# Masking the scores instead of the running maxima, and weight work moved ahead of the gate scan

### Which function is being tuned?

```python
q = layernorm(x)
ig, fg = concat(q, ctx, ctx) @ igate + b_i, concat(q, ctx, ctx) @ fgate + b_f   # one column per head
cs = cumsum(log_sigmoid(fg))
log_D = where(tril, cs[s] - cs[t] + ig[t], -inf)        # per head
m = max(log_D, axis=t)
C = (q_h @ ctx_h.T / 8) * exp(log_D - m)
n = maximum(abs(sum(C)), exp(-m))
h = C / (n + 1e-6) @ ctx_h
x = x + scale * layernorm(h per head)
x = x + ffn(layernorm(x))    # weights to 4 bits per block of 32, activations to 16 bits, each by its tensor's maximum
```

### What was edited?

GpSimd no longer fills the broadcast maxima in each step. Instead it fills the masked places of the stored scores with zero, all 32 blocks in one pass that stands in its program after the last normalisation of the first stage. The exponentials read the maxima as loaded, and the product limits them to 1 as it multiplies. The floor's square, two instructions of VectorE, becomes one of ScalarE; the order of VectorE's small instructions in a step changes. The maximum over the weights and the first piece's transposes move in front of the last gates, the first two splits in front of and behind the scan; the scan reads PSUM without a copy. ScalarE loads one table set for exp and log at its start, and the absolute value ahead of them is taken by VectorE.

```diff
-            sp.wait_ge(m_floor, 1)
...
+            for n in range(BATCH):
+                for half in range(HALVES):
+                    block = scores_of(n, half * NH * SEQ, NH * (SEQ, P)[half]).rearrange("p (q s) -> p q s", q=NH)[:, :, 0:P]
+                    pool.wait_ge(scores_evac, n * 2 + (half + 1))
+                    pool.affine_select(out=block, in_=block, compare_op=ALU.is_ge, fill=0.0, base=0,
+                                       pattern=[[0, NH], [1, P]], channel_multiplier=-1).then_inc(masked, 1)
...
-            def masks(n, v):
-
-                s = v % 2
-                loads = (n // 2 + 1) * 16 if isinstance(n, int) else max_count(v)
-                pool.wait_ge(max_loaded[s], loads)
-                apart(pool, loads)
-                pool.affine_select(out=max_hi[s], in_=max_bc[s][:, :, P:SEQ], compare_op=ALU.is_ge, fill=NEVER, base=0,
-                                   pattern=[[0, NH], [1, P]], channel_multiplier=-1)
-                pool.affine_select(out=max_bc[s][:, :, 0:P], in_=max_bc[s][:, :, 0:P], compare_op=ALU.is_ge, fill=NEVER,
-                                   base=0, pattern=[[0, NH], [1, P]], channel_multiplier=-1).then_inc(masked, 1)
...
-                lagging(masks, 0, b, u)
...
+            act.preload_act_table_set("natural_log_exp_and_others")
...
-                act.activation(w_tmp[r % 2], bank[7 - 7 * (r % 2)][:, :], ACT.Copy, scale=col(WMUL)).then_inc(w_sc, 1)
-
-
-            act.wait_ge(m_fz, 1)
-            act.activation(fabs, fz, ACT.Abs).then_inc(m_softplus_step, 1)
+                act.activation(w_tmp[r % 2], bank[r % 2][:, :], ACT.Copy, scale=col(WMUL)).then_inc(w_sc, 1)
+
+
+            act.wait_ge(w_fac, 1)
+            scale_weights(0)
             act.wait_ge(m_softplus_step, 1)
             act.activation(fexp, fabs, ACT.Exp, scale=-1.0).then_inc(m_softplus_step, 1)
             act.wait_ge(m_softplus_step, 2)
...
-            act.wait_ge(w_fac, 1)
-            for r in range(2):
+            for r in range(1, 3):
                 scale_weights(r)
             act.wait_ge(m_add, 1)
             act.activation(floor_nat[:, :, :], eneg.rearrange("p s b h -> p s (b h)"), ACT.Exp, scale=-1.0).then_inc(m_floor, 1)
-            for r in range(2, 9):
+            for r in range(3, 9):
...
-                act.wait_ge(masked, n + 1)
-                apart(act, n + 1)
+                loads = (n // 2 + 1) * 16 if isinstance(n, int) else reg[0] * 32 + (v // 2 + 1) * 16
+                act.wait_ge(max_loaded[s], loads)
+                apart(act, loads)
...
-                    last = act.activation(decay[s][:, NH * SEQ + place(h) * P:NH * SEQ + (place(h) + 1) * P], max_hi[s][:, h, :], ACT.Exp,
+                    last = act.activation(decay[s][:, NH * SEQ + place(h) * P:NH * SEQ + (place(h) + 1) * P], max_bc[s][:, h, P:SEQ], ACT.Exp,
...
+                act.activation(floor_w2[:, v % 2, :], floor_n[:, v % 2, :], ACT.Square,
+                               bias=col(W_SHIFT), scale=LN_EPS ** 0.5).then_inc(w2_ready, 1)
...
+            for n in range(BATCH):
+                if n == BATCH - 1:
+                    pe.wait_ge(w_dq, W_PARTS)
+                    pe.wait_ge(qt_ready, BATCH - 1)
+                    spread_column(0, w_rowmax, 1, w_allmax, home=0)
+                    batch_gates(GROUPS - 1)
+                    pe.wait_ge(w_fac, 1)
+                    transpose_weights(0)
+                    turn_gates(GROUPS - 1)
...
+            max_everywhere(0, w_allmax, 1, 1, home=0)
+            dve.tensor_scalar(sc[:, WP2:WP2 + 1].bitcast(U32), allmax[:, 0:1].bitcast(U32), 0x7F800000, None, ALU.bitwise_and).then_inc(w_scale_step, 1)
+            dve.wait_ge(w_scale_step, 1)
...
+            dve.scalar_tensor_tensor(fabs, fz, -1.0, fz, ALU.mult, ALU.max).then_inc(m_softplus_step, 1)
...
+            split_weights(0)
             dve.wait_ge(m_ln, 1)
...
-            dve.tensor_copy(a_row, bank[2][0:BATCH * NH, 0:SEQ]).then_inc(m_scan_scaled, 1)
-            dve.wait_ge(m_scan_scaled, 2)
-            dve.tensor_tensor_scan(run_max[:, :], a_row, a_row, -3.0e38, ALU.max, ALU.max).then_inc(m_scan, 1)
-            split_weights(0)
+            dve.tensor_tensor_scan(run_max[:, :], bank[2][0:BATCH * NH, 0:SEQ],
+                                   sc[0:BATCH * NH, LOWEST:LOWEST + 1].broadcast_to([BATCH * NH, SEQ]), -3.0e38,
+                                   ALU.max, ALU.max).then_inc(m_scan, 1)
+            split_weights(1)
             dve.wait_ge(m_mt, 1)
-            dve.tensor_tensor(flat(eneg), flat(eneg), bank[1][:, 0:P], ALU.add).then_inc(m_add, 1)
-            for r in range(1, 9):
+            dve.tensor_tensor(flat(eneg), flat(eneg), bank[7][:, 0:P], ALU.add).then_inc(m_add, 1)
+            for r in range(2, 9):
...
-            def normaliser_eps(n, v):
-                s = v % 2
-                dve.wait_ge(n_ready, n + 1)
-                dve.tensor_scalar(floor_w[:, s, :], floor_n[:, s, :], NORM_EPS, LN_EPS ** 0.5, ALU.add, ALU.mult).then_inc(w_ready, 1)
...
-                dve.tensor_tensor(part, part, scores_of(n, off, size), ALU.mult).then_inc(c_ready, 1)
+                dve.wait_ge(masked, 2 * n + (half + 1))
+                apart(dve, n)
+                dve.scalar_tensor_tensor(part, part, 1.0, scores_of(n, off, size), ALU.min, ALU.mult).then_inc(c_ready, 1)
...
-                dve.wait_ge(w_ready, n + 1)
-                dve.tensor_tensor(floor_w2[:, s, :], floor_w[:, s, :], floor_w[:, s, :], ALU.mult).then_inc(w2_ready, 1)
...
                 lagging(head_sums, 2, b, u)
+                lagging(normaliser_half, 2, b, u)
                 lagging(shift2, 4, b, u)
-                lagging(normaliser_half, 2, b, u)
+                lagging(normaliser, 2, b, u)
                 lagging(head_center, 2, b, u)
-                lagging(normaliser, 2, b, u)
                 lagging(lambda n, v: products(n, v, 0), 0, b, u)
-                lagging(normaliser_eps, 2, b, u)
```

More of the change, by code:

```diff
@@ L122, in bass_xattn_ffn @@
         floor_n = sb("floor_n", [P, 2, HALVES * NH])
-        floor_w = sb("floor_w", [P, 2, HALVES * NH])
         floor_w2 = sb("floor_w2", [P, 2, HALVES * NH])
@@ L151, in bass_xattn_ffn @@
             at(A_TMP + i * P, P).rearrange("p (s b h) -> p s b h", s=HALVES, b=BATCH) for i in range(7)]
-        a_row = at(A_TMP + 1024, SEQ)[0:BATCH * NH, :]
-        max_bc = [at(A_TMP + i * 1024, 1024).rearrange("p (h s) -> p h s", h=NH) for i in range(2)]
-        max_hi = [at(A_TMP + 2048 + i * 512, 512).rearrange("p (h s) -> p h s", h=NH) for i in range(2)]
+        max_bc = [at(A_TMP + 1024 + i * 1024, 1024).rearrange("p (h s) -> p h s", h=NH) for i in range(2)]
         decay = [at(A_TMP + 9216 + i * SCORES, SCORES) for i in range(2)]
@@ L176, in bass_xattn_ffn @@
         x_res = at(A_X, BATCH * HALVES * HID)
-        SX, INV_X, CG, SG, INV_G, SGK, CU, SU, INV_U, SGS, INV_GS, OUT_SCALE, SO, INV_O, CO, WMUL, WFAC, WP2, SGU = range(19)
+        SX, INV_X, CG, SG, INV_G, SGK, CU, SU, INV_U, SGS, INV_GS, OUT_SCALE, SO, INV_O, CO, WMUL, WFAC, WP2, SGU, W_SHIFT, LOWEST = range(21)
         def col(i):
@@ L248, in bass_xattn_ffn @@
         n_ready = sem("n_ready")
-        w_ready = sem("w_ready")
         w2_ready = sem("w2_ready")
@@ L507, in _ @@
             pool.memset(minus_half[:, :], -0.5)
+            pool.memset(col(LOWEST), -3.0e38)
+            pool.memset(col(W_SHIFT), NORM_EPS * LN_EPS ** 0.5)
             pool.wait_ge(masks_zeroed, 1)
@@ L558, in v_count @@
                 return reg[0] * 32 if v == UNROLL - 1 else reg[0] * 32 + 32
-            def max_count(v):
-                return reg[0] * 32 + (v // 2 + 1) * 16
             def gain(n, v):
@@ L704, in a_col @@
                     a_nat[:, half, bass.ds(n * NH + h, 1)]
+            reg = [None]
             def decays_low(n, v):
                 s = v % 2
-                act.wait_ge(masked, n + 1)
-                apart(act, n + 1)
+                loads = (n // 2 + 1) * 16 if isinstance(n, int) else reg[0] * 32 + (v // 2 + 1) * 16
+                act.wait_ge(max_loaded[s], loads)
+                apart(act, loads)
                 if due(n - 1):
@@ L757, in step3 @@
                 lagging(evac_xnt, 5, b, u)
-            over_batches(act, step3, 0, 2)
+            for b in range(2 * UNROLL):
+                step3(b, b % UNROLL)
+            with act.Fori(2, BATCH // UNROLL) as it:
+                reg[0] = it
+                for u in range(UNROLL):
+                    step3(it * UNROLL + u, u)
             norm2(BATCH - 4, 0)
@@ L914, in scores @@
                     last.then_inc(scores_ready, 1)
[L916 to L921, removed]
-                scores(n)
-                if n < BATCH - 1 and n % UNROLL == UNROLL - 1:
-                    batch_gates(n // UNROLL)
-                elif n > 0 and n % UNROLL == 0:
-                    turn_gates(n // UNROLL - 1)
-                if n + 2 < BATCH:
-                    transposes(n + 2, n % 2)
```

(39 more changed lines are left out.)

### What does the profiler show before the change?

The page is one execution under the profiler, slowest core; times in us unless marked ns, Lnnn a source line. Parts: engine busy times, 40 slices in busy tenths (PEclk is TensorE's granted clock), DMA queues, the critical chain, the costliest instruction groups (busy, mean ns, idle before and its releaser), DMA issues.

```text
span 497.9 us, 7279 instructions
## 1 busy us (share of the span) xinstructions
PE 354.9 (71%) x2108; PEld 249.5 (50%) x2108; DVE 389.5 (78%) x730; ACT 305.0 (61%) x432; POOL 228.5 (46%) x191
## 2 busy tenths in 40 slices
PE   2998867878777869149999999999500000599997
PEld 2776647868676768124444443333100000388886
DVE  5999387899999999844566459999997888756551
ACT  1676766565656463344545479999939997524220
POOL 4433123898899998400000027777757775000000
PEclk9999975555555555559999999999855555699999
DMA  8940062464335420100000003530323300224342
GB/s 323 384 173 0 20 158 85 126 170 127 122 89 162 135 84 1 58 27 0 0 0 0 0 1 165 214 127 0 144 110 109 144 1 0 84 86 170 115 138 84
DMA packets 27654, 48.98 MB, mean 98 GB/s; under 512 B 17968, under 2 KB 19696, under 8 KB 26096
## 3 DMA queue, kind: packets, MB, share of 16 engines
q1 hardware_dynamic: 27632, 48.73, 28.5%
HBM read 33.98 MB, written 14.75 MB: 98 GB/s over the span
## 4 chain that ended last, share of the span: by engine, by line
DVE 33%; PE 31%; ACT 15%; issue 11%; POOL 6%; DMA 1%; DVEq 1%; SPq 0%; ACTq 0%; POOLq 0%
PE psum L1012 15%; PE psum L1045 13%; POOL head_gain L567 5%; ACT arena L800 5%; ACT arena L826 4%; DVE umax L1414 4%; DVE gsmax L1439 3%; DVE arena L1256 3%; DVE floor_n L1245 2%; DVE wg_area L1444 2%; DVE sumsq L1261 2%; DVE bn_raw L1092 2%; DVE xmax L1310 2%; ACT arena L805 1%; DVE arena L1109 1%
## 5 line engine op out<-in xcount | busy, mean ns | idle before, releaser
L613 POOL TENSOR_TENSOR arena<-arena,wg_area 128x1024 int32 x24 | 56.8, 2366 | 100.3 <-DVE wg_area L1444 100.3
L976 PE MATMUL psum<-arena 128*128 128x66 f32 x256 | 68.9, 424 | 24.6 <-POOL arena L540 18.8
L976 PEld LDWEIGHTS psum<-arena 128*128 128x128 f32 x256 | 61.7, 331 | 29.9 <-issue 26.7
L1012 PE MATMUL psum<-arena,wu_parts 128*128 (+1 forms) x288 | 65.9, 380 | 4.3 <-ACT arena L797 3.5
L1045 PE MATMUL psum<-wd_parts,arena 128*128 128x256 f16 x576 | 64.5, 276 | 4.4 <-DVE arena L1557 4.4
L1012 PE MATMUL psum<-arena,wg_area 128*128 (+1 forms) x288 | 64.2, 387 | 3.3 <-DVE arena L1399 3.3
L1045 PEld LDWEIGHTS psum<-wd_parts,arena 128*128 128x128 f16 x576 | 57.0, 99 | 12.0 <-issue 4.7
L863 PE MATMUL psum<-ident,red 128*128 128x128 f32 x6 | 2.5, 410 | 70.5 <-DVE red L1377 54.0
L1407 DVE TENSOR_REDUCE gmax<-arena (+1 forms) x24 | 29.3, 1220 | 27.5 <-ACT arena L784 27.5
L1012 PEld LDWEIGHTS psum<-arena,wu_parts 128*128 128x128 f16 x288 | 27.0, 98 | 42.6 <-ACT arena L797 9.2
L1012 PEld LDWEIGHTS psum<-arena,wg_area 128*128 128x128 f16 x288 | 28.5, 99 | 38.8 <-issue 6.1
(11 more groups left out here) (149 smaller groups left out, 821.9 us busy)
## 6 DMA issues: line engine op xcount, KB each, us to landing
arena<-running_max SPq DMA_DIRECT2D x16, 512.0 KB, 3.8
up_spill<-arena SPq DMA_DIRECT2D x4, 1536.0 KB, 5.1
arena<-up_spill SPq DMA_DIRECT2D x4, 1536.0 KB, 6.6
arena<-x SPq DMA_DIRECT2D x8, 512.0 KB, 6.1
arena<-ctx_t SPq DMA_DIRECT2D x4, 1024.0 KB, 7.6
arena<-ctx_nat SPq DMA_DIRECT2D x16, 256.0 KB, 4.9
x_spill<-arena SPq DMA_DIRECT2D x8, 512.0 KB, 2.7
arena<-x_spill SPq DMA_DIRECT2D x8, 512.0 KB, 4.1
```

The lines of the kernel that those rows point to most:

```text
L613: pool.tensor_tensor(int_pair(c, j), int_pair(c, j), sigq[j], ALU.mult).then_inc(gs_ready, 1)
L976: last = pe.matmul(o, decay[s][:, place(h) * SEQ + half * P:place(h) * SEQ + (half + 1) * P], v_aug[v // PAIR][:, v % PAIR, 0, h, :], star ...
L1012: last = pe.matmul(bank[ft][:, :], parts[:, wp, k, ft * P:(ft + 1) * P], chunk_xq(c, xp, k), start=(n == 0 and k == 0), stop=(n == 2 and k ...
```

### How long did it take before?

| what | value |
|---|---|
| median time of 3 runs (lowest to highest) | 500.91 us (499.59 to 501.03) |
| the profiled execution: time, span | 499.68 us, 497.9 us |
| busy: DVE, PE, ACT, POOL (share of the span) | 389.5 us (78%), 354.9 us (71%), 305.0 us (61%), 228.5 us (46%) |
| mean granted clock of TensorE | 0.767 |
| POOL's `head_gain` (L567) starts, two steps that follow | 143.60 us, 152.11 us |
| first product of the attention stage on DVE (L1256) | 76.44 us |
| last step's `head_gain` on POOL | 194.09 us |

### What happened to the run time?

New time over old: 0.9842, so faster.

The changed kernel takes 492.75 us (491.38 to 493.05, four runs) against 500.46 us before (four runs): a ratio of 0.9842, 95% interval 0.9817 to 0.9867, or 7.7 us less. The forecast was 494 us.

What follows compares the result with a forecast made beforehand. The prediction took the attention stage's VectorE and GpSimd ring as the bound, with slack in TensorE and ScalarE. Terms of -7.8, -0.5 and +1.5 us summed to -6.8, about 494 us, 8 times in 10 between 487 and 501 us.

Steps and rivals of the forecast that it cites:

- A step is a ring, and the floor waits for the fill: Attention stage: VectorE and GpSimd form a ring of 8.51 us; VectorE's floor takes 0.60 us, ending only with GpSimd's 1.71 us fill.
- 0.6 us a step: Attention stage: moving both floor instructions to ScalarE takes about 0.60 us out of each step, 7.8 us over thirteen steps.
- The fill itself gives little more: Attention stage: taking GpSimd's fill out of the steps gains little more, because the products still wait for the residual.
- 0.5 us less in the tail: Tail, after the thirteen steps: the change gives another 0.5 us there.
- The first product 1.5 us later: Middle part: table load and copy leave, but mask blocks slow the splits and delay the values' means; net 1.5 us later.
- the case of splits that are not slowed: Middle part, better case: the first product comes 3 us earlier and the kernel takes 489 us; no chance of its own.
- the 76 us foreseen: Middle part: GpSimd's 32 mask blocks, up to 1.08 us each beside splits, last to about 76 us.
- the rival: Middle part: mask blocks stretched to 1.71 us end at about 93 us, giving 507 us; slower overall had 0.14.
- The sum: Whole kernel: -7.8 in the steps, -0.5 in the tail, +1.5 at the first product, -6.8 us in all.

### Why the prediction came out near the time, and where its steps missed

The main cause of the gain: a step of the attention stage is a ring of VectorE and GpSimd instructions, and the change takes VectorE's floor and GpSimd's fill out of it. The floor is the small term, made from the normaliser, that is added to the heads' variance (`head_var`); from that GpSimd makes `head_gain`, VectorE multiplies the heads by it (`head_scale`), GpSimd multiplies by the output scale and adds the residual, and VectorE's products and its sum of squares lead to the next `head_var`. The step went from 8.51 to 7.46 us, 13 steps from 106.76 to 96.78 us. Over these 13 steps, with the fill put back into them they took 100.25 us, with the floor put back on VectorE 101.89 us. In the whole kernel it is mostly the floor that pays: with the floor on ScalarE, the fill in the steps and no pass over the scores it took 493.63 us, against 492.75 us for the changed kernel, and the intervals of the two overlap. The ring in its parts, in a step behind 136 us (us from the start of one to the start of the next; the last three columns are the changed kernel with the floor back on VectorE, with the fill back in the steps, and with VectorE's old order of instructions):

| part of the ring | before | after | floor back | fill back | old order |
|---|---|---|---|---|---|
| `head_gain` to `head_scale` | 1.69 | 1.68 | 1.68 | 1.68 | 1.68 |
| to the output scale | 1.22 | 0.90 | 1.22 | 0.87 | 0.91 |
| to the residual | 1.54 | 1.55 | 1.54 | 1.54 | 1.54 |
| to the sum of squares | 2.86 | 2.27 | 2.35 | 2.27 | 2.35 |
| to `head_var` | 0.85 | 0.71 | 0.85 | 0.71 | 0.70 |
| to the next `head_gain` | 0.35 | 0.35 | 0.35 | 0.65 | 0.35 |

- **A step is a ring, and the floor waits for the fill: right.** The prediction read that the floor's instruction over 8 columns takes 0.60 us because it stands behind the fill on GpSimd. With the floor gone from VectorE the way from the residual to the sum of squares is 0.59 us shorter, and with the floor back but no fill the instruction took 0.16 us.
- **0.6 us a step: too small.** It measured 0.77 on average over the 13 steps, and 1.05 in the steps from 136 us on (the earlier ones had been shorter before, 7.5 to 8.25 us): 0.59 as forecast, 0.14 from the floor's square in front of `head_var`, which the sum left out, and 0.32 that was not seen. That last part is GpSimd's `rstd` over two columns, which took 1.24 us in those steps before and 0.70 after. Both it and VectorE's `head_scale` start as `head_gain` ends; `head_scale` came some 0.01 us ahead of it before and 0.01 us behind it after. Over the steps of all six kernels, the experiments' included, `rstd` took 1.22 to 1.25 us where it started between 0.025 us behind `head_scale` and 0.003 us ahead of it, and 0.69 to 0.70 us where it started 0.007 us ahead or more. In the steps from 136 us on it is long in the two kernels with the floor on VectorE and short in the four without it; one earlier step with VectorE's old order and the floor on ScalarE is long too (1.22 us). Why the floor mostly decides over these 0.01 us is not shown.
- **"The fill itself gives little more": wrong in size.** With the floor on ScalarE and the fill kept in the steps a step took 7.73 us, and without the fill 7.46: 0.27 us a step, 3.47 us in all. The products do wait for the residual, as the prediction said; but the second fill also holds `head_var` up (0.47 us instead of 0.17), and GpSimd's own instructions leave it no gap ahead of `head_gain`. The prediction noted that GpSimd waited 0.39 us in a step, but not that this room is less than the 0.60 us that it took out of the ring. The two parts overlap: taken out alone, with the rest of the change in place, the floor gives 6.5 us and the fill 4.9, and together they give 10.0.
- **0.5 us less in the tail: wrong in sign.** It grew by 0.48 us. The floor's leaving did give 0.67 us (with the floor back on VectorE the tail took 24.60 us, without it 23.93), but the new order, for which the sum had no term, puts the normaliser ahead of the centring, and in the tail the normaliser stands behind GpSimd's residual for 1.25 us. With VectorE's old order alone the tail took 22.73 us, 0.72 less than before the change; the order costs 1.20 us there and gains 0.07 in a step. In the whole kernel the two orders (491.03 us with the old one) are not told apart by their intervals.
- **The first product 1.5 us later: near, at 1.84 us (78.25 to 78.78 us in the three kernels with the pass, 76.44 before).** Without the pass over the scores the first product came at 73.97 us instead of 78.28, so the pass costs 4.31 us and the rest of the change saves 2.47; the prediction had 3 us for the case of splits that are not slowed. It put this saving down to the table load, the copy and the splits; but with the fill in the steps and no pass the first product came at 75.88 us, only 0.56 us earlier than before, as the first exponentials waited for two fills, and the other 1.91 us came only with the fill's leaving. The pass ended at 73.80 us, 2 us ahead of the 76 us foreseen, and the rival, blocks stretched to 1.71 us that hold TensorE up by 15 us, did not come about: a block took 0.71 us on average and 1.08 at most.
- **The sum.** -9.98 in the steps, +0.48 in the tail, +1.84 and -0.22 around the first product are -7.9 us, against -6.8 forecast; the medians differ by 7.7. The steps gave 2.2 us more than the forecast had and the tail 1.0 us less; that these misses partly cancel is luck, and brings the forecast nearer than its terms are.

The rows point to the mechanism behind most of this: a long VectorE instruction with two operands in SBUF and a GpSimd instruction that reads SBUF hold each other up. The products beside the residual took 1.88 us, and 1.21 us where they started behind it; the centring, which reads one operand from PSUM, took 0.69 us beside the residual. An instruction with one operand in SBUF was held up too where it was a `tensor_scalar` or a cast: the floor's took 0.60 us beside the fill and 0.16 without it, a split's cast 0.85 us beside the pass and 0.42 without it. The Trainium skill, "SBUF — State Buffer", sections "SBUF: two separate sides" and "Who interferes with whom", says so: a VectorE instruction with two SBUF inputs contends with a GpSimd instruction that reads SBUF, a cast or a `tensor_scalar` does so in a 2-port mode, and whoever starts first holds the shared ports for the whole instruction. By that rule `rstd` comes out long or short by who is first, and so it did, but for two steps of the kernel before, where it was long though it had started 0.001 and 0.003 us ahead. On "the whole instruction" the trace differs: VectorE's products of 512 columns, two SBUF inputs, took 0.67 us in the midst of GpSimd's `head_gain` of 1.65 us, and `head_scale` took 0.72 us although `rstd`, of 0.70 us, had started 0.01 us ahead of it.

### What carries over to other kernels?

In a ring of two engines, write down the start-to-start times of its parts and not only the instructions that leave: a small VectorE instruction that ends when a GpSimd one does costs what it waits, and each way out of the ring frees less once the other is taken. Work moved out of a loop into one pass has to be charged to what runs beside it: here the pass took 3.5 us out of the steps but brought the first product 2.4 us later than with the fill left in the steps (78.28 and 75.88 us), and the two kernels took 492.75 and 493.63 us, with intervals that overlap. An order that suits the loop should be looked at again in the tail, where other instructions stand beside it.

### What was not expected of the hardware?

One instruction of GpSimd over two columns took 0.70 or 1.24 us, and the step with it 0.3 us more, by whether VectorE's instruction started about 0.01 us behind or ahead of it; each kernel kept to one of the two in every step from 136 us on. And GpSimd's fill of 128x512 took 0.63 us alone, 1.71 us beside VectorE's products, and in the pass 0.71 us on average and at most 1.08 beside a split.
